# Encoder weights in two-unit transfers with 16 KB rows, second-layer biases added at the rounding, spans of 8 columns in attention, and a regrouped tail

### What does this kernel compute?

```python
def enc(W1, b1, g, be, W2, b2):
    h = gelu(_ln(x @ W1.T + b1, g, be), approximate=False)
    return (h @ W2.T + b2).reshape(Bsz, N, D)          # N = 4, D = 512
sr = enc(er_W1, ..., er_b2); si = enc(ei_W1, ..., ei_b2)
qr, qi, kr, ki, vr, vi = heads(sr @ Wq_r.T + bq_r), ...
ar = qr.kr + qi.ki;  ai = qi.kr - qr.ki                # per example and head, 4 x 4
w = softmax(sqrt(ar ** 2 + ai ** 2 + 1e-8) * HD ** -0.5)
attn_r, attn_i = (w @ vr) @ Wo_r.T + bo_r, (w @ vi) @ Wo_i.T + bo_i
R = attn_r @ int_Wr - attn_i @ int_Wi;  I = attn_r @ int_Wi + attn_i @ int_Wr     # per token
f = cos(phase between tokens i and j) * strength
sup_r, sup_i = sum_ij f * R_j, sum_ij f * I_j, both over their common length
amp = sqrt((sup_r @ Mr.T - sup_i @ Mi.T) ** 2 + (sup_r @ Mi.T + sup_i @ Mr.T) ** 2)
z = gelu(_ln(amp @ post_W.T + post_b))
y = relu(relu(concat(z, x) @ W_top1 + b_top1) @ W_top2 + b_top2) @ W_top3
```

### What does the change do?

- The encoder units before the early value unit (58 of 64) are stored in pairs in DRAM, two units side by side in each row of 16 KB, and each pair comes by one transfer of 2 MB. The ring keeps six slots, but a transfer waits until the second unit of the pair it overwrites is split.
- The first-layer bias takes one matmul per 512 columns instead of two: high and low words lie in rows 0 to 1 and 32 to 33 of one tile. The second-layer bias has no matmul; ScalarE adds it (Identity with a bias column) when it rounds the turned states, in four instructions of 128 columns where one of 512 was, and VectorE does the same for the rest.
- Attention uses four tiles of 8 examples (32 token columns) instead of two of 16. The order of tokens in SBUF and the right operand of queries and keys change with it, and the softmax weights are spread by four matmuls with 32 output rows each.
- In the tail, the first half's superposition is summed by VectorE before it is turned; measurement, amplitude, post and top products are made and handed on by halves; filling products move; two idle matmuls are gone. In the output projection one product changes its place, and the first interference product waits for one part of its operand at a time.

The diff, cut (a few reorderings and declarations are left out):

```diff
 TINY = 1.2e-38
-TILES = 2
+TILES = 4
...
     x_in = dram("x", [P, KT, P])
-    w_enc = [[dram("w1r", [KT, P, UNIT]), dram("w1i", [KT, P, UNIT])],
-             [dram("w2r", [KT, P, UNIT]), dram("w2i", [KT, P, UNIT])]]
+    w_enc = [[dram("w1r", [KT // 2, P, 2, UNIT]), dram("w1i", [KT // 2, P, 2, UNIT])],
+             [dram("w2r", [KT // 2, P, 2, UNIT]), dram("w2i", [KT // 2, P, 2, UNIT])]]
     w_split = dram("w_split", [SPLIT - QK + 1, P, UNIT])
     w_plain = dram("w_plain", [UNITS - TX + 2, P, UNIT])
...
 
+    def pair_source(u):
+        layer, e, k = (0, 0, u) if u < G1_I else (0, 1, u - G1_I) if u < G2_R else (1, 0, u - G2_R) if u < G2_I else (1, 1, u - G2_I)
+        return w_enc[layer][e][k // 2]
+
     def unit_source(u):
-        if u < G2_R:
-            return w_enc[0][u // KT][u % KT]
         if u == V_R:
             return w_split[0]
-        if u < G2_I:
-            return w_enc[1][0][u - G2_R]
         if u < QK:
-            return w_enc[1][1][u - G2_I - (u > V_R)]
+            k = u - G2_I - 1
+            return w_enc[1][1][k // 2][:, k % 2]
         if u < SPLIT:
             return w_split[u - QK + 1]
...
             with ExitStack() as same:
-                bias_raw = sb("bias_raw", [4, UNIT], F32, same)
-                bias_hi = sb("bias_hi", [4, UNIT], F32R, same)
-                bias_lo = sb("bias_lo", [4, UNIT], F32R, same)
+                bias_raw = sb("bias_raw", [BIAS_ROWS, UNIT], F32, same)
+                bias_words = sb("bias_words", [BIAS_ROWS, UNIT], F32R, same)
             q_st = sb("q_st", [P, 2, 2, D], F32, early)
             k_st = sb("k_st", [P, 2, 2, 2, D], F32, early)
             with ExitStack() as same:
-                sel = sb("sel", [4, 4, P], F32R, same)
-                vecs = sb("vecs_sb", [P, 4, KT], F32, same)
+                sel = sb("sel", [BIAS_ROWS, 2, P], F32R, same)
...
+        pair_loaded = [sem(f"pair_loaded{i}") for i in range(RAW // 2)]
+
         def loaded(u):
-            return raw_loaded[u % RAW], 16 * (u // RAW + 1)
+            slot = u % RAW
+            if u < V_R:
+                return pair_loaded[slot // 2], 16 * (u // RAW + 1)
+            return raw_loaded[slot], 16 * (u // RAW - (V_R - 1 - slot) // RAW)
 
...
 
         def turned_s(e, n):
-            return bank(4 * e + n).rearrange("p (x t b) -> p x t b", x=DT * GROUPS, t=TILES)
+            return bank(4 * e + n).rearrange("p (k g b) -> p k g b", k=DT, g=GROUPS)
 
...
-            for u in range(UNITS):
+            for u in range(0, V_R, 2):
+                if u >= RAW:
+                    for signal, value in released(u + 1 - RAW):
+                        sp.wait_ge(signal, value)
+                slot = u % RAW
+                sp.dma_start(raw[:, slot:slot + 2, :], pair_source(u)).then_inc(pair_loaded[slot // 2], 16)
+                if u == 2:
+                    load_x(1, 4, KT)
+                if u == 4:
+                    sp.wait_ge(S["bias_zeroed"], 1)
+                    sp.dma_start(bias_raw[0:2, :], enc_bias).then_inc(S["bias_loaded"], 16)
+                    sp.dma_start(bias_raw[LOW_ROW:BIAS_ROWS, :], enc_bias).then_inc(S["bias_loaded"], 16)
+            for u in range(V_R, UNITS):
                 if u >= RAW:
                     for signal, value in released(u - RAW):
                         sp.wait_ge(signal, value)
                 end = DT * TOP2 if u == TOP2W else UNIT
                 sp.dma_start(unit_raw(u)[:, 0:end], unit_source(u)[:, 0:end]).then_inc(raw_loaded[u % RAW], 16)
-                if u == 2:
-                    load_x(1, 4, KT)
                 if u == MEAS + 1:
                     load_x_again()
                 if u in (POST, TOPZ):
                     load_top(u - POST)
-                if u == 4:
-                    sp.dma_start(bias_raw[:, :], enc_bias).then_inc(S["bias_loaded"], 16)
             sp.wait_ge(S["y_ready_out"], 1)
             sp.dma_start(out.rearrange("b o -> o b"), y_row[:, :]).then_inc(S["out_stored"], 16)
             sp.wait_ge(S["out_stored"], 16)
...
 
-            def bias_words(k):
+            def bias_high(k):
 
                 at = slice(k * 512, (k + 1) * 512)
-                act.wait_ge(S["bias_loaded"], 16)
-                act.copy(bias_hi[:, at], bias_raw[:, at]).then_inc(S["bias_hi_ready"], 1)
+                act.wait_ge(S["bias_loaded"], 32)
+                act.copy(bias_words[:, at], bias_raw[:, at]).then_inc(S["bias_hi_ready"], 1)
                 if k < 3:
                     return
-                act.wait_ge(S["ident_made"], 1)
-                act.copy(sel[:, :, :], ident[0:4, 0:4].unsqueeze(2).broadcast_to([4, 4, P])).then_inc(S["sel_ready"], 1)
+                act.copy(sel[:, :, :], mask[0:BIAS_ROWS, 0:2].unsqueeze(2).broadcast_to([BIAS_ROWS, 2, P]))\
+                   .then_inc(S["sel_ready"], 1)
 
             def std(e):
...
                 act.wait_ge(S["s_turned"], 4 * e + n + 1)
-                act.copy(tokens_of(s_of(e, 0), n), turned_s(e, n))\
-                   .then_inc(S["s_hi_ready"], 1)
+                for kt in range(DT):
+                    act.activation(tokens_of(s_of(e, 0), n)[:, kt], turned_s(e, n)[:, kt], ACT.Identity,
+                                   bias=vecs[:, 4 + e, n * DT + kt:n * DT + kt + 1]).then_inc(S["s_hi_ready"], 1)
 
...
-            act.wait_ge(S["meas_done"], 2)
-            act.activation(tc[:, :], bank(1), ACT.Square).then_inc(S["meas_sq"], 1)
-            act.wait_ge(S["amp_in"], 1)
-            act.activation(ta[:, :], tb[:, :], ACT.Sqrt).then_inc(S["amp_ready"], 1)
+            for i, squares_of in enumerate((tb, tc)):
+                act.wait_ge(S["meas_done"], i + 1)
+                act.activation(squares_of[:, :], bank(i), ACT.Square).then_inc(S["meas_sq"], 1)
+                act.wait_ge(S["amp_in"], i + 1)
+                act.activation(ta[:, cols_of(i)], squares_of[:, 0:DH], ACT.Sqrt).then_inc(S["amp_ready"], 1)
             act.wait_ge(S["var2_ready"], 1)
...
             def s_rest(e, n):
-                dve.wait_ge(S["s_hi_ready"], 4 * e + n + 1)
-                dve.tensor_tensor(tokens_of(s_of(e, 1), n), turned_s(e, n), tokens_of(s_of(e, 0), n), ALU.subtract)\
-                   .then_inc(S["s_lo_ready"], 1)
+                dve.wait_ge(S["s_hi_ready"], DT * (4 * e + n + 1))
+                for kt in range(DT):
+                    dve.scalar_tensor_tensor(tokens_of(s_of(e, 1), n)[:, kt], turned_s(e, n)[:, kt],
+                                             vecs[:, 4 + e, n * DT + kt:n * DT + kt + 1], tokens_of(s_of(e, 0), n)[:, kt],
+                                             ALU.add, ALU.subtract).then_inc(S["s_lo_ready"], 1)
 
             def tmp(g):
...
+            for i, squares_of in enumerate((tb, tc)):
+                dve.wait_ge(S["meas_sq"], i + 1)
+                dve.tensor_tensor(squares_of[:, 0:DH], squares_of[:, 0:DH], squares_of[:, DH:D], ALU.add)\
+                   .then_inc(S["amp_in"], 1)
 
             dve.wait_ge(S["post_done"], 1)
...
+                        if layer == 0 and k == BIAS_IN + c:
                             add_bias(layer, e, c)
                     if k < KT - 1:
                         mm.then_inc(S["w_used"], 1)
 
             def add_bias(layer, e, c):
-                if layer + e == 0:
+                if e == 0:
                     pe.wait_ge(S["sel_ready"], 1)
                     pe.wait_ge(S["bias_lo_ready"], 4)
-                for rows_of in (bias_hi, bias_lo):
-                    pe.matmul(bank(4 * e + c), sel[:, 2 * layer + e, :], rows_of[:, c * 512:(c + 1) * 512],
-                              start=False, stop=False)
+                pe.matmul(bank(4 * e + c), sel[:, e, :], bias_words[:, c * 512:(c + 1) * 512],
+                          start=False, stop=False)
 
             def turn_z(e, k):
                 if (e, k) == (0, 0):
...
                 for kt in range(DT):
                     for j, (a_, b_) in enumerate(THREE):
-                        mm = pe.matmul(fill_bank(f), w[a_][:, which, kt, :], s_of(part, b_)[:, kt, :],
+                        spans = s_of(part, b_)[:, kt, :].rearrange("p (x t b) -> p t x b", t=TILES, b=SPAN)
+                        mm = pe.matmul(fill_bank(f), w[a_][:, which, kt, :], spans,
                                        start=kt + j == 0, stop=kt == 3 and j == 2)
                 mm.then_inc(S["proj_done"], 1)
...
                         for t in range(TILES):
-                            at = slice(g * P + t * P // TILES, g * P + (t + 1) * P // TILES)
-                            mm = pe.matmul(bank(4 + g)[t * P // TILES:(t + 1) * P // TILES, h * wide:(h + 1) * wide],
+                            at = slice(t * P + g * 32, t * P + (g + 1) * 32)
+                            mm = pe.matmul(bank(4 + g)[t * 32:(t + 1) * 32, h * wide:(h + 1) * wide],
                                            q_st[:, ft % 2, h, at], k_st[:, ft % 2, h, :, at], start=True, stop=True)
```

(132 more changed lines are left out.)

29 lines of the change are left out of this document (10 added, 19 removed).

### Where does the old version spend its time?

One profiled execution on the slowest core, in us unless ns is written; L12 is line 12 of the kernel. 1 busy time (PEld: TensorE's weight loads), 2 busy tenths in 40 slices (PEclk: granted clock), 3 DMA queues, 4 the chain that ended last, 5 costly groups with the idle time before them and its releaser, 6 DMA issues.

```text
span 432.5 us, 5394 instructions; the slowest of 8 cores (428.9 to 432.5 us)
## 1 busy us (share of the span) xinstructions
PE 408.6 (94%) x2096; PEld 328.3 (76%) x2096; DVE 286.0 (66%) x415; ACT 279.5 (65%) x409; POOL 23.8 (6%) x29
## 2 busy tenths in 40 slices
PE   0969999989999999999999999999999999999997
PEld 0747678677688777888778888777787788889986
DVE  2668877958998689797384343623754668879620
ACT  3468766899878998885565968797564262322323
POOL 2300000000000000000000000000000025213000
PEclk9999999999999999999999999999999999999999
DMA  7999999999999999999998414020350077630000
GB/s 205 304 337 341 350 348 336 348 343 329 325 347 342 349 339 343 347 334 315 321 302 296 154 42 154 42 98 0 107 187 24 2 248 247 236 145 2 2 1 2
DMA packets 13732, 96.14 MB, mean 222 GB/s; under 512 B 1701, under 2 KB 1718, under 8 KB 2310
## 3 DMA queue, kind: packets, MB, share of 16 engines
q1 hardware_dynamic: 13402, 95.46, 65.0%
q0 software_dynamic: 304, 0.33, 0.5%
HBM read 95.78 MB, written 0.00 MB: 221 GB/s over the span
## 4 chain that ended last, share of the span: by engine, by line
PE 63%; DMA 24%; ACT 6%; DVE 5%; issue 1%; SPq 0%; ACTq 0%
PE high_banks L1067 11%; DMA raw<-w1r 10%; PE low_banks L1120 8%; DMA raw<-w1i 7%; PE high_banks L1241 7%; DMA raw<-w2r 7%; PE low_banks L1107 5%; PE low_banks L1067 5%; DVE w_lo L732 4%; PE low_banks L1317 3%; PE high_banks L1217 3%; PE low_banks L1217 3%; ACT w_hi L430 2%; PE high_banks L1134 2%; PE low_banks L1160 2%; PE low_banks L1184 2%
## 5 line engine op out<-in xcount | busy, mean ns | idle before, releaser
L732 DVE TENSOR_TENSOR w_lo<-raw,w_hi 128x1024 fp32r<-128x1024 f32 x144 | 169.5, 1219 | 66.7 <-ACT w_hi L430 66.5
L430 ACT CAST w_hi<-raw 128x1024 fp32r<-128x1024 f32 x144 | 143.2, 1046 | 43.0 <-DMA raw<-w1r 19.9
L1067 PE MATMUL low_banks<-w_hi,x_hi 128*128 128x512 f32 x64 | 27.5, 429 | 16.5 <-DVE w_lo L732 16.5
L1067 PE MATMUL low_banks<-w_hi,hs 128*128 128x512 f32 x128 | 42.2, 398 | 0.9 <-DVE w_lo L732 0.9
L1067 PE MATMUL high_banks<-w_hi,hs 128*128 128x512 f32 x128 | 41.9, 396 | 0.0
L1120 PE MATMUL low_banks<-hs,w_hi 128*128 128x512 f32 x128 | 39.9, 393 | 0.0
L1067 PEld LDWEIGHTS low_banks<-w_hi,x_hi 128*128 128x128 f32 x64 | 12.7, 198 | 23.1 <-issue 13.9
L1067 PEld LDWEIGHTS low_banks<-w_hi,hs 128*128 128x128 f32 x128 | 24.0, 188 | 8.0 <-DVE w_lo L732 2.1
L1067 PEld LDWEIGHTS high_banks<-w_hi,hs 128*128 128x128 f32 x128 | 24.0, 188 | 6.2 <-issue 1.5
L1067 PE MATMUL high_banks<-w_hi,x_hi 128*128 128x512 f32 x64 | 26.2, 410 | 2.1 <-DVE w_lo L732 2.0
L1120 PEld LDWEIGHTS low_banks<-hs,w_hi 128*128 128x128 f32 x128 | 23.7, 188 | 4.9 <-issue 0.2
(11 more groups left out here) (214 smaller groups left out, 714.5 us busy)
## 6 DMA issues: line engine op xcount, KB each, us to landing
raw<-w1r SPq DMA_DIRECT2D x16, 1024.0 KB, 15.3
raw<-w1i SPq DMA_DIRECT2D x16, 1024.0 KB, 15.0
raw<-w2r SPq DMA_DIRECT2D x16, 1024.0 KB, 14.2
raw<-w2i SPq DMA_DIRECT2D x16, 1024.0 KB, 14.2
raw<-w_plain SPq DMA_DIRECT2D x14, 1024.0 KB, 5.2
raw<-w_split SPq DMA_DIRECT2D x8, 1024.0 KB, 9.8
raw<-x SPq DMA_DIRECT2D x1, 1024.0 KB, 8.9
a_sum<-w_plain SPq DMA_DIRECT2D x1, 1024.0 KB, 7.2
```

The lines of the kernel that those rows point to most:

```text
L430: act.copy(words(h)[0], unit_raw(u)[:, half * HALF:(half + 1) * HALF]).then_inc(S["w_hi_ready"], 1)
L732: dve.tensor_tensor(lo, unit_raw(u)[:, half * HALF:(half + 1) * HALF], hi, ALU.subtract)\
L1067: mm = pe.matmul(bank(4 * e + c), x[a_][:, k, :], w[b_][:, chunk * 512:(chunk + 1) * 512], start=k + j == 0, stop=k == KT - 1 and j == 2)
```

### How long did it take before?

| | us |
|---|---|
| median of 3 runs | 434.85 (433.74 to 436.05) |
| profiled execution, time | 434.44 |
| its span (slowest core) | 432.5 |
| spans of the 8 cores | 428.9 to 432.5 |
| TensorE matmul busy | 408.6 (94%) |
| VectorE busy | 286.0 (66%) |
| ScalarE busy | 279.5 (65%) |
| chain that ended last | PE 63%, DMA 24%, ACT 6%, DVE 5%, issue 1% |

### What happened to the run time?

Change in run time: -0.27%.

The changed kernel takes 433.53 us where the kernel before takes 434.44 us (medians of 38 runs each); the ratio is 0.9973, 95% interval 0.9960 to 0.9987, so 1.2 us faster. The profiled execution took 432.74 us, its span 430.7 us (425.6 to 430.7 us over the cores).

The account below looks back on a forecast made before the run. Weight DMA, at 344 GB/s, was taken to set the pace up to about 148 us, TensorE from then on. Gains and losses summed to -3.5 us, from 434.85 to about 431.3 us, range 426 to 438.

Parts of the forecast that it names:

- the pair transfers: In the DMA part: -1.5 us from rows twice as long, +2.7 us because TensorE needs both units landed.
- the score matmuls: Behind the encoders: 64 records of half the width instead of 32 in 1.90 us, +0.5 us each, 2 us for four.
- first four second-layer bias pairs: Bias matmuls from 154.70 to 171.10 us, 0.87 us a pair, counted as only -0.5 us since DMA's pace is close.
- last four bias pairs: Later second-layer bias matmuls in the TensorE part, 0.87 us a pair; removing them was to give -3.5 us.
- a better rate: In the DMA part, rows twice as long may raise the rate by an estimated 1%, -1.5 us; no row priced it.
- the wait for the second unit: TensorE starts a pair only when both units have landed: up to +2.7 us where it takes over the chain.
- starving of the DMA queue: Part of the strongest slower case: pair ring starves the queue during Gelu chunks, scores cost 7.6 us more, giving 440 us.
- The rounding with the bias in it: In the TensorE part: rounding in 16 pieces lets TensorE wait about 1 us, +1.0 us.
- the weight spreading: Spreading the weights, 0.81 us and more, four times, should halve: -1.5 us.
- TensorE's wait of 0.83 us before the first interference product: The wait at 329.6 us was to go, counted as -0.8 us.
- The sum of the first half's superposition: The first half's sum, 1.83 us, was to become four transposes, -0.9 us.
- 1.4 us forecast: In the tail: the first half's sum as four transposes, -0.9 us, and split amplitude and top products, -0.5 us.

### Why was the prediction wrong?

The forecast was -3.5 us, the measured change -1.2 us (0.9973 of the kernel before, 0.9960 to 0.9987). The sign was right, but two steps were wrong and in opposite directions: the pair transfers cost far more than was counted, and the score matmuls, counted as a loss, were a gain. The traces are cut at TensorE's first matmul of the values, which stands behind 58 of the 64 encoder units, and at its first query matmul, behind the last unit (us, medians of the cores):

| stretch | predicted | measured |
|---|---|---|
| start to the values (pair transfers, first four second-layer bias pairs) | +0.7 | +8.2 |
| values to the end of the encoders (last four bias pairs) | -3.5 | -3.4 |
| behind the encoders (rounding, scores, spreading, waits, tail) | -0.7 | -7.0 |

The stretches add up to -2.2 us for the median core; the slowest core, which sets the time, gained less. That the sum came as near as it did is luck: an error of +7.5 us stood against one of -6.3 us.

**The main cause of the small gain: pair transfers.** The forecast gave them -1.5 us for a better rate and +2.7 us for the wait for the second unit, once. With single transfers put back, and the rest of the change kept, the kernel took 0.970 of the kernel before (0.957 to 0.983), and the values started at 199.1 us instead of 206.5 us: the pairs cost 7.4 us in the traces, more than all that the change gained behind the encoders. 4.2 us of it are there when TensorE turns the first encoder's normalized rows (85.1 and 89.3 us), 6.5 us when it turns the second's (135.6 and 142.1 us). The two traces come from different chips, and 7.4 us is rather too little: the ratios differ by 2.7%, some 12 us with 6 us either way, and on one chip pair transfers with rows of 8 KB had their values 9.4 us later than single transfers (208.6 and 199.1 us). The step that failed was to count the pair as one delay at the point where TensorE takes over the chain. It lies in a loop: landing, splits into high and low words, reissue. The changed kernel's first pair lands at 13.3 us and is given back at 19.1 us; before, the first unit was split from 9.2 us and given back at 12.7 us. The forecast named starving of the DMA queue only as the way to a slower end, and it happened in part: the DMA engines were busy 0.93 to 0.97 of the time from 100 to 180 us, where they had been at 0.99 to 1.00. In the slices in which core 0's rate fell to 278 and 266 GB/s its chain has ScalarE at layer norm and Gelu pieces between the splits (96.0 to 99.5 us and 148.4 to 151.9 us).

Which part of the pair does it was taken apart in further runs. Giving slots back in pairs, with single transfers each with its own signal, moves the end of the encoders from 226.4 to 228.5 us and the median run from 426.5 to 427.7 us, and leaves the DMA share at 0.99 to 1.00. One wait more, so that no unit is split before both have landed, moves the end of the encoders to 233.2 us and the median run to 432.4 us, and brings the share down to 0.95 to 0.98. That run was on another chip, and the intervals of the two ratios (0.974, 0.961 to 0.987, and 0.988, 0.984 to 0.991) overlap, so its price of about 4.7 us rests on the marks, on the share, and on the kernel before, which took nearly the same beside both (medians 438.3 and 437.9 us). One transfer of 2 MB with rows of 16 KB instead of the two takes the ratio to 0.9988 (0.9958 to 1.0017) and the median run to 437.4 us. So the wait for both and the single transfer cost about as much each, and the release in pairs little. That the last step costs 1.1% is measured; whether by the size, the longer rows or the one signal, and why, is open.

**The better rate did not come.** The rate fell, from 340 to 343 GB/s on the eight cores between 20 and 100 us to 328 to 338 GB/s (core 0: 343 to 329), with the DMA engines at a share of 0.99 to 1.00 both times. The forecast of 1% more, -1.5 us, had no row behind it. The Trainium skill ("DMA: Bandwidth & Descriptors", Measured) has transfers become more efficient with size, from 78% of the peak at 1 MB to 97% at 16 MB, for one core alone and transfers issued from GpSimd; here, with eight cores reading 1 MB units at some 340 GB/s each and SyncE issuing, doubling the size gained nothing that these runs show. Rows of 8 KB in the same 2 MB transfers gave 325 to 332 GB/s on four cores, where single transfers gave the same cores of that chip 335 to 338, so the longer rows are not what lowers the rate; but that kernel's time has no interval and gives no verdict.

**The later bias pairs were priced right.** A pair of matmuls, which adds the second-layer bias to 512 columns, was taken at 0.87 us. From the values to the end of the encoders the time fell from 30.7 to 27.3 us: 3.4 us for four pairs, of 3.5 us forecast. Of the first four, in the stretch where DMA sets the pace, 0.5 us was forecast; what they gave is open, as no trace of the kernel before stands beside one with the bias change on the same chip.

**The rounding with the bias in it was forecast to cost 1.0 us and cost 1.9 us.** With second-layer biases at the rounding alone in the kernel before, the time behind the encoders went from 201.8 to 203.7 us, on every core within 0.3 us. VectorE makes 16 instructions in 4.24 us where four took 2.48 us, and now ends the chain there. From the values on, bias matmuls out and rounding in pieces together are worth 3.3 - 1.9 = 1.4 us, so it is not this part that ate the gain.

**The score matmuls were forecast with the wrong sign.** The change makes twice as many of them with half the columns each, and the forecast was +2.0 us for the four scores. A score took 1.03 to 1.10 us instead of 1.90 to 1.97 us, 3.5 us less in all: 64 matmul records that start 16 ns apart where 32 started 59 ns apart. The step that failed was to let the time per record fall by less than half with half the columns; it fell to a little over a quarter. A record lasts 219 ns (272 ns before), so many are under way at once: the new ones write 32 output rows each, in four places, the old ones 64 in two. The Trainium skill ("TensorEngine Tiling (Array Packing)", Theoretical Speedup) states up to 4x where one dimension is at most 32 and up to 2x at 64; by that rule, twice as many matmuls of half the columns at twice the overlap take half the time, and the trace agrees within 0.12 us a score. The rule fits the weight spreading too, where each of four matmuls now has 32 output rows instead of 128: 0.20 us instead of 0.81 to 1.01 us, 2.8 us less in all where 1.5 us was forecast. No run changed the tiles alone; both readings rest on the durations in the traces of the two kernels.

**The rest was near.** TensorE's wait of 0.83 us before the first interference product went, as forecast, and a second of 0.6 us before a later one with it. The sum of the first half's superposition, 16 matmuls in 1.83 us, became four transposes of 0.77 us, and from there to the end of the span core 0 gained 1.7 us (44.2 to 42.5 us), of 1.4 us forecast.

### What carries over to other kernels?

Where a small ring feeds a stage that is bound by DMA, a coarser transfer is not one delay but a longer loop: count from landing, over all the work until the slots come back, to the reissue, and ask what is still queued while a slower engine pauses; if coarser release is wanted, keep a signal for each unit. A matmul of few output rows is priced by how many of its kind run beside it, not by the time per record of another tile shape. And when a bundle of changes moves the time little, marks on the critical engine, one for each stage and read on every core, tell which parts cancel: within some tenths of a microsecond where TensorE sets the pace (here behind the encoders), but only within some microseconds where DMA does, as there the cores of one run lay 4 to 5 us apart and the chips differed too. Keep a trace of the kernel before on each chip that is used.

### What did the runs show of the hardware that was not expected?

- One transfer of 2 MB with rows of 16 KB cost 1.1% of the kernel against two of 1 MB with rows of 8 KB used in the same way (0.9988 and 0.9878 of the kernel before, intervals apart), with eight cores reading at about 330 GB/s each.
- The DMA rate of the cores fell by 1 to 4% (340 to 343 GB/s before, 328 to 338 GB/s after) at an unchanged busy share of 0.99 to 1.00, so that share alone does not tell that the weights come as fast as they can.
- 64 fp32 records with 32 output rows, to four places of 32 rows in turn, started 16 ns apart and took 1.03 us together, though each lasted 219 ns.
- Two matmuls with a contraction of 4 rows, put between full ones of 0.227 us each, cost 0.87 us and not 0.45 us: four such pairs out gave 3.3 to 3.4 us.
